# Unread products in TensorE's idle time at the front of attention and in the experts' prep

## The diff under test

Products that nobody reads are added to TensorE's stream. In attention 13 products of 512 columns (split float32 operands, one pass each) come ahead of the plan, into a bank of the scores. In the experts' prep six products of 512 columns (plain float32) stand between the first `turn_y` and the wait for `diag`; in the loop one product of 256 columns stands ahead of every `turn_y` of steps 1 to 7, and one ahead of the logits' place in steps 1 to 6, all into the free half of the logits' bank. All read `ident` and `y`, or the attention's input, which are in SBUF at that point. Nothing else is changed.

```diff
@@ attention_layer, the tensor engine's block
+            for _ in range(13):
+                nc.tensor.matmul(psum[:, 0, :], xx[0][:, 0, 0:P], xx[0][:, 1, 0:BT], start=True, stop=True)
             everywhere(pe, pe_s, pe_plan, PE, work)
@@ experts, the tensor engine's block
+            def keep_busy(out, columns):
+                nc.tensor.matmul(out, ident[:], y[:, 1, TT * P - columns:TT * P], start=True, stop=True)
+
             turn_y(0)
+            for _ in range(6):
+                keep_busy(bank(6), BT)
             pe.wait_ge(S["diag"], DC)
             pe.wait_ge(S["constants"], 1)
             nc.tensor.matmul(bank(7, 0, D), ones[:], diag, start=True, stop=True).then_inc(S["wrow_bank"], 1)
...
             for step in range(1, UN + 3):
                 if step < UN:
+                    keep_busy(bank(7, D), D)
                     turn_y(step)
                 if 0 <= step - 2 < UN:
                     turn_x2(step - 2)
+                if step < UN - 1:
+                    keep_busy(bank(7, D), D)
                 if 0 <= step - 3 < UN:
                     logits(step - 3)
```

## What the kernel has to compute

```python
x = rmsnorm(hidden_states, ln1_w)
q = jnp.einsum('bsh,dh->bsd', x, q_w).reshape(b, s, NH, QHD)[..., :NOPE]
kv = jnp.einsum('bsh,dh->bsd', x, kv_w)
...
attn_out = jnp.einsum('bsd,hd->bsh', attn, o_w)
hid = hidden_states + attn_out
x2 = rmsnorm(hid, ln2_w).reshape(-1, h)
logits = x2 @ gate_w.T
probs = jax.nn.softmax(logits, axis=-1)
top_w, top_i = jax.lax.top_k(probs, TOPK)
...
sgu = x2 @ sh_gu_w.T
sg, su = (sgu[..., :SHI], sgu[..., SHI:])
shared = jax.nn.silu(sg) * su @ sh_down_w.T
return hid + (routed + shared).reshape(b, s, h)
```

## Baseline

| | |
|---|---|
| time, median of 3 runs | 1598.48 us (1595.65 to 1598.66) |
| profiled execution, its own time | 1596.47 us |
| its span | 1594.6 us |
| TensorE busy | 1485.8 us, 93% of the span |
| VectorE busy | 1020.2 us, 64% |
| ScalarE busy | 856.4 us, 54% |
| GpSimd busy | 517.8 us, 32% |
| mean granted clock of the profiled run | 0.963 |
| granted clock, 250 to 260 us | 0.50 |
| granted clock, 260 to 270 us | 0.54 |
| granted clock, 270 to 280 us | 1.00 |
| granted clock, 1220 to 1230 us | 0.92 |
| granted clock, 1230 to 1240 us | 0.50 |
| granted clock, 1270 to 1280 us | 1.00 |

### Its profile

One profiled execution on the slowest core, in us unless ns is written; L12 is line 12 of the kernel. 1 busy time (PEld: TensorE's weight loads), 2 busy tenths in 40 slices (PEclk: granted clock), 3 DMA queues, 4 the chain that ended last, 5 costly groups with the idle time before them and its releaser, 6 DMA issues. The chain is left out here.

```text
span 1594.6 us, 29988 instructions
## 1 busy us (share of the span) xinstructions
PE 1485.8 (93%) x9725; PEld 1266.7 (79%) x9725; DVE 1020.2 (64%) x2388; ACT 856.4 (54%) x2007; POOL 517.8 (32%) x525
## 2 busy tenths in 40 slices
PE   5999996899999999999999999999996986999988
PEld 4899984788888888888888888888874865777757
DVE  5577763677777776776786786777774676222225
ACT  5688874555555555564564555555542401455434
POOL 2112110332332232232332332332332102777760
PEclk8999997999999999999999999999997698999998
DMA  3000001000000000000000000000000642333336
GB/s 115 2 29 15 15 15 34 7 9 13 8 15 8 7 14 7 7 20 1 7 20 1 7 20 1 7 20 1 1 1 30 174 97 86 98 105 102 104 116 231
DMA packets 47796, 62.48 MB, mean 39 GB/s; under 512 B 13360, under 2 KB 34560, under 8 KB 47552
## 3 DMA queue, kind: packets, MB, share of 16 engines
q1 hardware_dynamic: 40096, 40.36, 8.3%
q0 software_dynamic: 7584, 20.72, 4.2%
HBM read 44.41 MB, written 16.65 MB: 38 GB/s over the span
## 5 line engine op out<-in xcount | busy, mean ns | idle before, releaser
L1245 POOL TENSOR_TENSOR a_prob<-a_prob,a_inv 128x256 f32<-128x256 f32 (+6 forms) x224 | 284.5, 1284 | 495.8 <-DVE a_inv L1225 486.9
L1172 ACT ACTIVATE a_pthi<-psum 128x512 fp32r<-128x512 f32 (+3 forms) x384 | 174.3, 490 | 81.5 <-PE psum L1096 75.4
L1221 DVE TENSOR_TENSOR a_ptlo<-psum,a_pthi 128x512 fp32r<-128x512 f32 (+3 forms) x384 | 197.3, 548 | 30.2 <-ACT a_pthi L1172 27.3
L1165 ACT ACTIVATE a_prob<-psum,a_nmx 128x256 f32<-128x256 f32 (+6 forms) x224 | 177.7, 793 | 50.4 <-PE psum L1096 18.2
L1214 DVE TENSOR_REDUCE a_nmx<-psum 128x1 f32<-128x128 f32 (+7 forms) x256 | 194.0, 758 | 8.7
L1096 PE MATMUL psum<-ident,a_prob 128*128 128x128 f32 x1120 | 161.5, 275 | 8.1 <-DVE a_ptlo L1221 5.6
L1096 PEld LDWEIGHTS psum<-ident,a_prob 128*128 128x128 f32 x1120 | 132.6, 141 | 28.6 <-issue 6.7
L67 PE MATMUL psum<-a_qkhi 128*128 128x512 f32 (+4 forms) x384 | 140.2, 365 | 1.9 <-ACT a_probfirst L1165 0.7
L1149 ACT ACTIVATE a_qkhi<-psum 128x512 fp32r<-128x512 f32 x128 | 76.6, 598 | 114.8 <-PE psum L69 110.7
L67 PE MATMUL psum<-a_pthi,a_vhi 128*128 128x512 f32 (+3 forms) x384 | 133.2, 347 | 1.9 <-DVEq L983 1.4
L69 PE MATMUL psum<-a_pthi,a_vlo 128*128 128x512 f32 (+3 forms) x384 | 133.7, 348 | 0.0
(11 more groups left out here) (335 smaller groups left out, 3953.7 us busy)
## 6 DMA issues: line engine op xcount, KB each, us to landing
e_wr<-picked_rows SPq DMA_DIRECT2D x16, 512.0 KB, 10.5
e_wr<-in_moe_w SPq DMA_DIRECT2D x8, 512.0 KB, 5.7
g_xf<-in_xT SPq DMA_DIRECT2D x8, 256.0 KB, 3.5
x<-g_x SPq DMA_DIRECT2D x8, 256.0 KB, 2.0
aw_in<-in_aw_v SPq DMA_DIRECT2D x8, 256.0 KB, 2.7
aw_in<-in_aw_o SPq DMA_DIRECT2D x8, 256.0 KB, 2.7
x_rows<-e_x2t SPq DMA_DIRECT2D x8, 256.0 KB, 2.1
e_wr<-in_moe_w SPq DMA_DIRECT2D x2, 1024.0 KB, 9.0
```

Source lines behind the costliest of these rows:

```text
L1165: return nc.scalar.activation(probs(s)[:, 0:keys], scores(s), ACT.Exp, bias=nmx[:, s % 8:s % 8 + 1], accum_out=tot[:, s % 8:s % 8 + 1])
L1172: return nc.scalar.activation(to, of, ACT.Copy)
L1221: return nc.vector.tensor_tensor(to, of, hi.bitcast(F32), ALU.subtract)
L1245: return nc.gpsimd.tensor_tensor(x, x, by, ALU.mult)
```

## Timing with the edit

Change in run time: -0.38%.

| | before | changed |
|---|---|---|
| time, median of 6 runs | 1597.71 us (1595.65 to 1598.66) | 1591.65 us (1589.94 to 1591.94) |
| ratio, with its 95% interval | | 0.9962 (0.9949 to 0.9975) |
| profiled execution, its own time | 1596.47 us | 1589.94 us |
| its span | 1594.6 us | 1588.1 us |
| mean granted clock of the profiled run | 0.963 | 0.974 |

The changed kernel is 6.1 us faster by the medians, where 9 us were forecast. TensorE is busy 3.6 us longer in a span that is 6.5 us shorter: it does more work, at a higher clock.

What follows compares the result with a forecast made beforehand. TensorE, at the lower granted clock, was taken as the limit in attention's front and the prep. From 1598.5 us, 2.3 for attention and 6.7 for the prep were subtracted: about 1589.5 us, range 1583 to 1600.

Steps and rivals of the forecast that it cites:

- The prep's step: Experts' prep loop: a step, limited by TensorE, falls from 3.31 to about 2.7 us; five steps gain 3 us.
- the halving: Experts' prep loop: if the clock holds at full, a step's old TensorE work halves to 1.65 us.
- The feared case: Prep: short fills don't hold the clock, cost 0.85 us each, 11 us in all; time near 1607 us; slower 0.12.
- The prep's two ends: Before and behind the prep's five steps: front gains about 1 us, unfilled tail about 2.5 us.
- The front: Front of the experts' prep, ahead of the five steps: gains about 1 us.
- The tail without fills: End of the experts' prep, without added products, up to 1261.44: gains about 2.5 us.
- The first shared products: Shared expert's first products, right behind the prep: gain a little more, behind VectorE's routing; no size given.
- attention's term: Front of attention: 13 products in idle time lift the clock; two projections take 3.6 instead of 6.1 us, gaining 2.3.

## Review

### Why the prediction was right, and what it had too large

**The main cause is the clock in the experts' prep.** With the added products TensorE's granted clock there is 1.00 in place of 0.50, and the prep, from its first turn to the first shared product, takes 29.77 us in place of 34.91. The kernel with the prep's added products alone took 1592.10 us, beside 1597.85 for the kernel before and 1591.65 for the whole change: by the medians the prep brings practically the whole gain of 6.1 us (5.75, with an interval of 4.3 to 8.6).

**The prep's step came out as sized, but not by the limit that was forecast.** The forecast said that a step of 3.31 us would fall to about 2.7: the old work halves to 1.65, two fills (the added products) add 0.85, and VectorE, ScalarE and their handovers make up the rest. Steps take 2.63 us, and all of that is TensorE's own work without idle time: 1.68 us of turns and logits and 0.95 us of fills. VectorE is busy 9.91 of 10 us but sets the pace only behind those steps, from 1246.75 us on. So the halving was right, the fills cost 0.1 us more than forecast, and that the sum came so near is in part luck. From the first `turn_x2` to the fifth logits, five steps, the gain is 2.81 us (15.98 to 13.17), where 3 was forecast.

**The added products inside the loop had to be there.** With only the six ahead of the loop (attention's kept) the clock fell to 0.50 inside it, the prep took 34.45 us and the kernel 1595.81. With only those inside the loop the clock rose inside it, the prep took 32.49 us and the kernel 1594.55. With both the prep took 29.77: 0.5 and 2.4 us alone, 5.1 together. The feared case, fills that don't raise the clock and cost 11 us, did not come: in the trace without the six, where the loop began at the low clock, the clock was up from about 1236.5 us, after three slow fills.

**The prep's two ends were sized too large.** The front, from the first turn to the first `turn_x2`, was to give about 1 us and gave 0.45 (10.75 to 10.30): it waits for the loaded column and for VectorE and ScalarE, whose work did not get shorter in step with TensorE's (the two products on VectorE that make `diag` took 3.83 us before and 3.67 after, its copy of a turn 0.69 in both). The tail without fills, from the fifth logits to the first shared product, was to give 2.5 us and gave 1.88 (8.18 to 6.30): waits for VectorE and ScalarE came to light, since VectorE had fallen behind, and the clock fell again at about 1252.5 us. The first shared products, which were to gain a little, ran at that low clock as before and lost a little: from their start to the first activation took 6.23 us in place of 5.82.

**The step that failed, as far as the times show, is attention's term, 2.3 us.** At the front the mechanism was right: the 13 products fit into the idle time, they lift the clock by its end, and the two projections take 3.59 us in place of 6.12, which is 2.5 us (the forecast's own figures, 6.1 and 3.6, give 2.5 too; its sum went by 2.3). But little of it reaches the end. With attention's products alone the kernel took 1597.50 us, 0.35 below the kernel before, with an interval of the ratio from 0.9982 to 1.0; and the whole change is only 0.45 us below the kernel that lacks them. The traces show two reasons. First, the forecast measured from a single trace in which the clock rose late: in two other traces of kernels with this front unchanged the same two projections took 5.09 and 5.14 us, not 6.12, so that the gain there is about 1.5 us. Secondly, the clock can fall at a later wait. In two of the five traces with attention's products it fell near 300 us, at waits that all three traces with the unchanged front passed at the full clock, and attention as a whole then took 961.52 and 961.70 us, against 961.76 and 961.78 in those two traces without the products (963.20 in the one with the late rise); in the other three it took 959.93 to 960.31.

A third explanation was tried, and the times speak against it. Behind the prep, the last long wait of the shared expert took the clock down in all four traces with attention's products that left it unfilled, and in neither of the two without them. In the trace with attention's products alone this cost 1.62 us of a lead of 2.31 over the trace before. Filling that wait in the changed kernel shortened the stretch between the last two activations of the shared expert from 9.15 to 7.50 us. But the same fill took the kernel before from 1597.30 to 1594.60 us, which it could not if the clock never fell there. So the fall seems to be usual there too, and not the price of the change. That is argued from the times: no trace of the kernel before shows the fall.

What stays open is the exact worth of attention's products. The interval for them alone holds anything from nothing to 2.9 us, so that the times settle neither the 1.5 us of the front nor the 2.3 that were forecast, and eight traces, one execution each, can't say how often the clock falls where.

The range, 1583 to 1600 us, held the time, and the direction was right; the drop of 9 us was 3 us too large, by the medians about two of them in attention's term and about one at the ends of the prep.

### What to carry to other kernels

A stage in which TensorE looks fully busy can still run at half its clock, and there products that nobody reads can pay for themselves: in the prep's steps they cost 0.44 and 0.51 us at the full clock, and the step went from 3.31 to 2.63 us. Read the granted clock of each stage before counting its busy time, and put the fills both into the wait ahead of the stage and into the stage itself, since in the prep either alone gave less than half of what both gave. And don't price a fall or rise of the clock from one trace: the same instructions met it at other places in other executions, by more than a microsecond.

### What the runs showed of the hardware

- TensorE was busy 10.00 of 10 us with turns of 128 columns and logits of 16 columns, from about 1238 to 1261 us, and the granted clock stayed at 0.50 all through. With two products of 256 columns added to each step the clock rose by itself, in the kernel that entered the loop at 0.50.
- At an unchanged front of attention, after nearly the same idle time (6.23 to 6.31 us), the clock rose about 5.8, 3.6 and 3.7 us after the first projection began in three traces (worked out from the mean clock of the microsecond in which it rose). The Trainium skill, in "TensorE: Matmul & The Clock Gate", section "What's actually happening", says that the activity window by which the clock is set runs freely and doesn't start with the kernel, so that the point of the change varies between runs, by 500 ns to either side. These traces agree that the point varies, but by more than that, with 5.8 against 3.6 us; that a freely running window is the reason, no run here shows.
- An idle time of the same length took the clock down in some executions and not in others. At the shared expert's last long wait, 2.18 us, it stayed at 1.00 in two of six traces (the product behind it 1.97 us) and fell in four (2.66 to 3.04 us); at the first, 2.75 us, it stayed in three of eight (1.96 and 1.97) and fell in five (2.71 to 3.55); at the second, about 3.5 us, it fell in all eight (2.98 to 3.65).
